# Attention steps of an adaLN block: plain transposes of scaled probabilities, rope halves swapped by DMA, values projected in every step

## What was changed

- The diagonal operand `weigh` goes. ScalarE writes the exponentials back into the PSUM scores, VectorE scales them by 1024/sum on the way to SBUF a step later, and TensorE turns them with plain transposes. The next scores of a bank wait for that scaling.
- ScalarE evacuates q and k once each, in place of two half copies; two DMAs per tensor swap the halves in SBUF, and GpSimd takes them up in the next step. GpSimd also does the key's low half, which VectorE did.
- Values are projected in every step, for a pair of heads and two token tiles, 12 matmuls of 256 columns. The turned probabilities get two buffers, and are used a step after they were turned.

The blocks below run, in this order, on SyncE (the DMAs), GpSimd, ScalarE, VectorE and TensorE; each engine works through its steps in the order shown.

```diff
+            def swap_halves(n, i, evacuated, fresh):
+                sp.wait_ge(evacuated, n + 1)
+                if not fresh:
+                    sp.wait_ge(rope_sin, n * 2 + (i - 1))
+                half = HD // 2
+                for to, of in ((0, half), (half, 0)):
+                    sp.dma_start(swapped[to:to + half, i], biased[of:of + half, i]).then_inc(swap_landed[i], 16)
...
+            def rotate(n, fresh):
+                for i, (low, cos_done) in enumerate(((q_lo, q_cos), (k_lo, k_cos))):
+                    pool.wait_ge(swap_landed[i], n * 32)
+                    if not fresh:
+                        pool.wait_ge(low, n - 1)
+                    nc.gpsimd.tensor_tensor(rotated[:, i], swapped[:, i], cos_sin[:, 1], ALU.mult).then_inc(rope_sin, 1)
+                    pool.wait_ge(rope_sin, n * 2 + (i - 1))
+                    pool.wait_ge(cos_done, n)
+                    nc.gpsimd.tensor_tensor(rotated[:, i], rotated[:, i], turned[:, i], ALU.add).then_inc(rope_done, 1)
...
-                nc.scalar.activation(swapped[0:half, i], qk_bank[i][half:HD, :], ACT.Identity,
-                                     bias=bias_qk[half:HD, i, column(h)])
-                nc.scalar.activation(swapped[half:HD, i], qk_bank[i][0:half, :], ACT.Identity,
-                                     bias=bias_qk[0:half, i, column(h)]).then_inc(done, 1)
+                    act.wait_ge(swap_landed[i], n * 32)
+                nc.scalar.activation(biased[:, i], qk_bank[i][:, :], ACT.Identity,
+                                     bias=bias_qk[:, i, column(h)]).then_inc(done, 1)
...
                     if project:
+                        evacuate(n, 0, q_psum, q_swap, h_lead + j, first and j == 0)
                     if split:
+                        split_rotated(n, 0, q_split, o)
...
+                    for use in range(2 if normalise else 0):
+                        turned_high(n, j, use, uses)
+                    if project:
+                        evacuate(n, 1, k_psum, k_swap, h_lead + j, first and j == 0)
+                    if split:
+                        split_rotated(n, 1, k_split, o)
+                    if normalise:
+                        turned_high(n, j, 2, uses)
                     if score:
+                        exponentials(n, j, 0)
+                        value_high(n, j, uses)
+                        exponentials(n, j, 1)
+                        exponentials(n, j, 2)
+                    if value:
+                        ctx_high(n, h_lag + j)
...
+            def scale_probs(n, slot):
+                dve.wait_ge(rcp_done, n - 2)
+                for qt in S_TILES:
+                    o, w = S_OFF[qt], P * (qt + 1)
+                    nc.vector.tensor_scalar(prob[:, slot, o:o + w], s_flat[:, o:o + w],
+                                            row_rcp[:, slot, qt:qt + 1], P_SCALE, ALU.mult, ALU.mult).then_inc(prob_done, 1)
...
                     if normalise:
                         invert_sums(n, 1 - j % 2)
+                        scale_probs(n, 1 - j % 2)
+                    if low_pending(first, h_lag, j):
+                        ctx_low(n - 4, h_lag + j - 1)
                     if norm:
                         norm_step(j, norm, uses)
+                    if project:
+                        times_cos(n, 0, q_swap, q_cos, h_lead + j, first and j == 0)
+                    for use in range(2 if normalise else 0):
+                        turned_low(n, j, use, uses)
+                    if score:
+                        row_maxima(n, j, 0)
+                        row_maxima(n, j, 1)
                     if project:
                         times_cos(n, 1, k_swap, k_cos, h_lead + j, first and j == 0)
+                    if score:
+                        row_maxima(n, j, 2)
+                    if normalise:
+                        turned_low(n, j, 2, uses)
...
+            def scores(n, j, fresh, bank):
...
-                        pe.wait_ge(exp_done, n * 4 - 12 + (1, 3, 4)[bank])
+                    pe.wait_ge(prob_done, n * 4 - 12 + (1, 3, 4)[bank])
...
-                        last = nc.tensor.matmul(bank[:, o:o + P], prob[:, j % 2, S_OFF[qt] + kt * P:S_OFF[qt] + (kt + 1) * P],
-                                                weigh[:, j % 2, qt], start=True, stop=True)
+                        last = nc.tensor.transpose(bank[:, o:o + P], prob[:, (j + 1) % 2, of:of + P], ident[:, :])
...
                     if project:
                         project_head(n, 0, b, h_lead + j, q_psum, q_cos, first and j == 0, norm if j == 0 else None)
                         project_head(n, 1, b, h_lead + j, k_psum, k_cos, first and j == 0, norm if j == 0 else None)
                     if norm:
                         norm_step(j, norm, uses)
+                    for use in range(2 if normalise else 0):
+                        turn_probs(n, j, use, uses)
+                    for bank in range(len(S_BANKS) if score else 0):
+                        scores(n, j, first and j == 2, bank)
+                    if normalise:
+                        turn_probs(n, j, 2, uses)
                     if score:
+                        project_values(j, *value_pair(b, h_lead, h_lag, j), uses)
                     if value:
-                        apply_values(n, j, split, j == J - 1 and project)
-                if project:
-                    project_values(b, h_lead, uses, range(1, QT))
+                        apply_values(n, j, split)
```

More of the change, by code:

```diff
@@ L41 @@
 QUADS = H // J
+PAIR = 2
 GROUP = 64
@@ L61 @@
 S_BANKS = [(3,), (2, 0), (1,)]
+S_TILES = [qt for tiles in S_BANKS for qt in tiles]
 T_OFF = {0: 0, 1: 512, 3: 896, 2: 1024}
 T_USES = [(0,), (1, 3), (2,)]
-T_WIDTH = [512, 512, 256]
 def adaln_block(nc, xT, wqkvT, bqkv, woT, bvT, bo, wfc, wproj, cT, wmod, rope, out):
@@ L115, in adaln_block @@
         tern_sign, tern_mask = zip(groups(swapped[:, :, :].rearrange("p i n -> p (i n)").bitcast(BF16)),
-                                   groups(pT_split[:, :, :].rearrange("p t n -> p (t n)").bitcast(BF16)))
+                                   groups(prob[:, 0].bitcast(BF16)))
         ident = sb("ident", [P, P], F32)
-        weigh = sb("weigh", [P, 2, QT, P], F32)
         ident_b = sb("ident_b", [P, P], BF16)
@@ L240, in batch @@
                 g = b * QUADS + QUADS
-                quad(g - 1, b, 3 * J, 2 * J, Uses(u))
-                quad(g, b + 1, 0, H - J, Uses(u + QUAD_USES))
-                out_product(b, Uses(u + 2 * QUAD_USES))
+                quad(g - 1, b, 3 * J, 2 * J, Uses(u, 1))
+                quad(g, b + 1, 0, H - J, Uses(u + QUAD_USES, 1))
+                out_product(b, Uses(u + 2 * QUAD_USES, 1))
                 u = u + turns
-                quad(g + 1, b + 1, J, 0, Uses(u + 2 * QUAD_USES), norm=second_norm(b))
-                ffn(b, Uses(u + (3 * QUAD_USES + LN_USES)))
-                quad(g + 2, b + 1, 2 * J, J, Uses(u + (3 * QUAD_USES + LN_USES + FC + MS_USES)))
+                quad(g + 1, b + 1, J, 0, Uses(u + 2 * QUAD_USES, 1), norm=second_norm(b))
+                ffn(b, Uses(u + (3 * QUAD_USES + LN_USES), 1))
+                quad(g + 2, b + 1, 2 * J, J, Uses(u + (3 * QUAD_USES + LN_USES + FC + MS_USES), 1))
             batch(0, LOOP_BASE, PIECES)
-            with eng.Fori(1, B - 1) as b:
-                batch(b, b * BATCH_USES + (LOOP_BASE + PIECES), 0)
+            if unrolled:
+                for b in range(1, B - 1):
+                    batch(b, b * BATCH_USES + (LOOP_BASE + PIECES), 0)
+            else:
+                with eng.Fori(1, B - 1) as b:
+                    batch(b, b * BATCH_USES + (LOOP_BASE + PIECES), 0)
             b, g = B - 1, B * QUADS
             u = b * BATCH_USES + LOOP_BASE + PIECES
-            quad(g - 1, b, 3 * J, 2 * J, Uses(u))
-            quad(g, B, 0, H - J, Uses(u + QUAD_USES), drain=True)
+            quad(g - 1, b, 3 * J, 2 * J, Uses(u, 1))
+            quad(g, B, 0, H - J, Uses(u + QUAD_USES, 1), drain=True)
             out_product(b, None)
-            uses = Uses(u + QUAD_USES + 3 * J)
+            uses = Uses(u + QUAD_USES + DRAIN_USES)
             for step in range(J):
@@ L289, in splits_weights, with t_width, t_cols, value_pair @@
             return isinstance(g, int) and g < QUADS - 1 and j < 3
+        def t_width(use):
+            return min(S, S_COLS - use * S)
+        def t_cols(use):
+            return slice(use * S, use * S + t_width(use))
+        def value_pair(b, h_lead, h_lag, j):
+            return (b, h_lead) if j >= PAIR else (b if h_lead else b - 1, h_lag + PAIR)
+        def low_pending(first, h_lag, j):
+            return not first and (j > 0 or h_lag > 0)
+        def turned_in_out_product(g, j):
+            return isinstance(g, int) and g == QUADS + 1 and j == 0
         def runs(first, drain, j):
@@ L319, in load_wmod, with load_ternary @@
                     .then_inc(wmod_loaded[part], 16)
+            def load_ternary(piece):
+                if piece < 2:
```

(181 more changed lines are left out.)

132 lines of the change are left out of this document (37 added, 95 removed).

## The computation

```python
h = layernorm(x) * (1 + ca) + sa                  # modulation from silu(c) @ wmod
q, k, v = heads(h @ Wq.T + bq), heads(h @ Wk.T + bk), heads(h @ Wv.T + bv)
q, k = q * cos + rotate_half(q) * sin, k * cos + rotate_half(k) * sin
weights = softmax(causal(q @ k.T / sqrt(128)))    # per head
x = x + ga * (merge(weights @ v) @ Wo.T + bo)
h = layernorm(x) * (1 + cb) + sb
h = square(relu(h @ ternary(W_fc).T))             # 1024 wide
x = x + gb * (rms_norm(h) @ ternary(W_proj).T)
```

## Baseline

| | |
|---|---|
| time, median of 3 | 909.59 us (908.92 to 913.08) |
| the profiled execution | 906.73 us, span 904.9 us |
| busy: TensorE | 821.4 us (91%) |
| ScalarE | 666.0 us (74%) |
| VectorE | 617.9 us (68%) |
| GpSimd | 556.6 us (62%) |
| mean granted TensorE clock | 0.977 of full |

### Profiler output for the unedited kernel

One profiled execution on the slowest core, in us unless ns is written; L12 is line 12 of the kernel. 1 busy time (PEld: TensorE's weight loads), 2 busy tenths in 40 slices (PEclk: granted clock), 3 DMA queues, 4 the chain that ended last, 5 costly groups with the idle time before them and its releaser, 6 DMA issues.

```text
span 904.9 us, 15510 instructions
## 1 busy us (share of the span) xinstructions
PE 821.4 (91%) x5064; PEld 500.4 (55%) x5064; DVE 617.9 (68%) x1043; ACT 666.0 (74%) x1408; POOL 556.6 (62%) x454
## 2 busy tenths in 40 slices
PE   6579898999979889999999889899999889999966
PEld 4136565667446546666646446576646536676622
DVE  4697878777776867787716867577816867775335
ACT  3768888889828789898808789698918878895236
POOL 1776868668527759686707669586806749683005
PEclk7889999999999999999999999999999999999988
DMA  6520201000100001000000001000000001000000
GB/s 210 186 71 24 70 25 47 1 1 2 47 1 1 1 1 47 2 1 1 1 1 1 1 10 39 3 2 1 1 1 2 0 1 48 1 1 1 1 1 23
DMA packets 11345, 19.92 MB, mean 22 GB/s; under 512 B 1152, under 2 KB 4224, under 8 KB 11264
## 3 DMA queue, kind: packets, MB, share of 16 engines
q1 hardware_dynamic: 11264, 18.91, 6.2%
HBM read 16.81 MB, written 2.10 MB: 21 GB/s over the span
## 4 chain that ended last, share of the span: by engine, by line
PE 53%; ACT 21%; DVE 11%; issue 8%; POOL 5%; DMA 1%; POOLq 0%; ACTq 0%; DVEq 0%; SPq 0%
PE t_bank L928 12%; PE q_bank L867 11%; PE k_bank L867 10%; PE s_bank L867 7%; PE ctx_bank L867 7%; ACT prob L532 5%; PE t_bank L867 3%; ACT swapped L486 2%; ACT swapped L488 2%; ACT pT_split L508 2%; ACT arena L582 1%; DVE v_split L665 1%; ACT arena L493 1%; POOL swapped L416 1%; DVE arena L659 1%
## 5 line engine op out<-in xcount | busy, mean ns | idle before, releaser
L423 POOL TENSOR_TENSOR rotated<-swapped,turned 128x512 f32<-128x512 f32 x128 | 176.9, 1382 | 86.3 <-issue 75.2
L416 POOL TENSOR_TENSOR swapped<-swapped,cos_sin 128x512 f32<-128x512 f32 x128 | 169.9, 1327 | 62.3 <-ACT swapped L488 61.7
L678 DVE TENSOR_TENSOR pT_split<-t_bank,pT_split 128x512 f16<-128x512 f32 (+1 forms) x192 | 115.0, 599 | 131.4 <-ACT pT_split L508 131.4
L928 PEld LDWEIGHTS t_bank<-weigh,prob 128*128 128x128 f32 x1280 | 168.4, 192 | 32.0 <-issue 10.0
L928 PE MATMUL t_bank<-weigh,prob 128*128 128x128 f32 x1280 | 178.7, 279 | 6.3 <-issue 2.8
L508 ACT ACTIVATE pT_split<-t_bank 128x512 f16<-128x512 f32 (+1 forms) x192 | 100.4, 527 | 106.4 <-PE t_bank L928 104.8
L532 ACT ACTIVATE prob<-s_bank,neg_max 128x512 f32<-128x512 f32 (+3 forms) x256 | 130.9, 520 | 16.2 <-DVE neg_max L691 16.1
L867 PE MATMUL s_bank<-k_split,q_split 128*128 128x512 f16 (+3 forms) x768 | 127.3, 302 | 10.8 <-POOL q_split L428 10.8
L867 PE MATMUL ctx_bank<-pT_split,v_split 128*128 128x512 f16 (+3 forms) x768 | 114.8, 299 | 1.9 <-DVE pT_split L678 1.9
L691 DVE TENSOR_REDUCE neg_max<-s_bank 128x1 f32<-128x512 f32 (+3 forms) x256 | 108.3, 480 | 1.4 <-PE s_bank L916 0.6
L867 PE MATMUL t_bank<-w_split,h_split 128*128 128x512 f16 x384 | 93.4, 385 | 11.5 <-DVE v_split L665 10.4
(11 more groups left out here) (128 smaller groups left out, 1278.6 us busy)
## 6 DMA issues: line engine op xcount, KB each, us to landing
residual<-in_wqkvT SPq DMA_DIRECT2D x9, 512.0 KB, 4.9
x_in<-in_xT SPq DMA_DIRECT2D x4, 512.0 KB, 4.9
arena<-in_woT SPq DMA_DIRECT2D x1, 2048.0 KB, 11.8
residual<-in_xT SPq DMA_DIRECT2D x4, 512.0 KB, 3.9
out_T<-residual SPq DMA_DIRECT2D x8, 256.0 KB, 2.2
arena<-in_wqkvT SPq DMA_DIRECT2D x3, 512.0 KB, 7.7
residual<-in_wmod SPq DMA_DIRECT2D x1, 1024.0 KB, 10.2
residual<-in_wmod SPq DMA_DIRECT2D x1, 512.0 KB, 6.0
```

What stands on the lines that cost most here:

```text
L416: nc.gpsimd.tensor_tensor(swapped[:, i], swapped[:, i], cos_sin[:, 1], ALU.mult).then_inc(rope_sin, 1)
L423: nc.gpsimd.tensor_tensor(rotated[:, j % 2, i], swapped[:, i], turned[:, i], ALU.add).then_inc(rope_done, 1)
L678: nc.vector.tensor_tensor(pT_split[:, 1, cols], bank[:, 0:w], pT_split[:, 0, cols], ALU.subtract).then_inc(t_free, 1)
L928: last = nc.tensor.matmul(bank[:, o:o + P], prob[:, j % 2, S_OFF[qt] + kt * P:S_OFF[qt] + (kt + 1) * P], weigh[:, j % 2, qt], start=True, ...
```

## Timing with the edit

The edit cost 1.8% of the run time.

| | before | after |
|---|---|---|
| time, median | 910.94 us (908.92 to 913.08, 4 runs) | 927.47 us (924.65 to 930.62, 4 runs) |
| ratio after to before | | 1.0182, 95% interval 1.0131 to 1.0233 |
| span of the profiled execution | 904.9 us | 923.1 us |
| busy: TensorE, VectorE, ScalarE, GpSimd | 821.4, 617.9, 666.0, 556.6 us | 779.6, 667.8, 565.7, 555.3 us |
| mean granted TensorE clock | 0.977 | 0.949 |

The account below looks back on a forecast made before the run. TensorE bounds the kernel before; after, the loop through PSUM sets 8.9 us a step, 0.85 less, over 64 heads 54 us and a few more at the seams: 850 us, range 812 to 893.

Parts of the forecast that it names:

- the multiplication: Whole kernel: 0.85 us gained per attention step, over 64 heads, gives 54 us, and a few more at the seams.
- The forecast for the clean step: Attention step in the clean stretch: 8.9 us after the change, 0.85 less than before.
- The loop through PSUM: Attention step: scores, last transposes, copies, exponentials, inversion, scaling and two transpose groups take 8.5 us, about 8.9 with hand-overs.
- TensorE at 8.0 to 8.5: TensorE's own work in an attention step, in us, after plain transposes save 1.2 to 1.7 us of it.
- The transposes: TensorE, each step: ten plain transposes take 0.6 to 1.1 us in place of about 2.3 for twenty weighted ones.
- The way to the other side: The loop, with ScalarE and VectorE in order, doesn't overlap: 10.2 us a step, about 938 us; chance of slower 0.08.

## Afterwards

### Why the prediction was wrong

- **Main cause.** The changed kernel is slower because the layer norm's chain (a sum on GpSimd, a ones matmul, VectorE, ScalarE) now stands ahead of the transposes on TensorE and of the copies of what they turn on VectorE and ScalarE, inside the loop from the scores of one step to those of the next, and its sum stands behind GpSimd's rope operations. With the first two norm steps moved to the end of the attention step on TensorE, VectorE and ScalarE, and nothing else, it took 893.65 us in place of 927.47; with the sums alone put ahead of GpSimd's rope operations, 903.37 us. Before, the norm stood behind the transposes, and GpSimd did its sum first: the three steps after an out product, by the starts of ScalarE's copies of the context, then ran at 10 us each, the third with half a quad's values in it, against 13.0, 12.7 and 10.2 after, each with a quarter of them.
- **The step that failed** was the multiplication: a gain per step, read in one clean stretch of 40 us, times 64 heads. Only 36 of the 64 steps, marked by the one context copy that each head has, are free of norm, FFN, out product, start and end. They gained 25.7 us, and the out products and the end 10.3 more. The start and the quads with a norm, of which the forecast said nothing, lost 19.0 + 11.4 + 17.8 us, the FFN crossings 6.0. The norm's new place could be read from the diff. It isn't the whole miss: with the norm moved the gain is 15 us, where 60 were forecast.
- **The forecast for the clean step was right in its time, and partly by luck.** 8.9 us were expected, 8.70 measured, 9.75 before. The loop through PSUM (scores, exponentials, scaling, transposes) was expected to set it, with TensorE at 8.0 to 8.5. TensorE itself fills the 8.70 us without a gap, and the loop ends with it: in a clean step the scaling is done at 598.99 us, the key projection ahead of the next transposes at 599.04. The loop has next to no slack for anything that is put into it.
- **The transposes were sized a little low.** 0.6 to 1.1 us were expected for a step's ten, 1.32 measured, 2.3 before. The lower figure came from a row of 0.06 us, which is that of the mask's bf16 matmul; the transposes are fp32. The Trainium skill, "TensorE: Matmul & The Clock Gate", section "Terms", gives transpose mode as four times faster for fp32. Here ten plain transposes cost 1.7 times less than the weighted ones: the measurement decides.
- **The way to the other side was named, with the wrong place.** The forecast said that the loop might not overlap and cost 10.2 us a step everywhere. It overlapped in clean steps and broke in the steps with a norm, and the end was on the slow side all the same.
- **The swap by DMA was not priced at all.** In the clean stretch it is off the chain of work: it lands in 2.3 us (median) and is used a step later. At the start it queues behind a 2 MB load, and the first rope product came 10.4 us after the swap's issue. With one head of that load in place of sixteen, on top of the moved norm, the time fell from 893.65 to 887.90 us.
- **The FFN crossings** were not in the forecast either. They are 6.0 us longer after, about 10 like for like, and no edit brought them back (103.9 to 105.5 us, 98.7 before). The trace shows TensorE standing 5.8 us at each: GpSimd's residual operations of the FFN come ahead of its rope operations, ScalarE waits 7.03 us for the rotated q, and the copies of the turned probabilities stand behind that. It is the same kind of loss, rare work ahead of the loop's own, but no run tested it.
- **Clock.** The granted clock was 1.00 over quads 1 and 2 before and 0.93 after, where TensorE stood for the norm; with the norm moved it was 0.96. Over the whole execution it was 0.949 in the changed kernel and 0.949 with the norm moved, so those 33.8 us didn't come with a higher mean clock. How much of the loss against before (0.977) is the clock and how much the waits themselves wasn't separated.

### What to carry to other kernels

A gain that is read in the clean stretch counts only for the steps that look like it: list the stages, count the steps of each, and read in the diff where the rare work (a norm, a load, a split, an FFN's last operations) lands in every engine's order. A pipeline that has been tightened until two chains tie has no room left for that work, so give it a place behind the loop's own instructions, and have the engine that starts its chain do so first. A small transfer that is put on a shared queue in each step has to be looked at where the large loads are, not only in the steady state.

### What the runs showed of the hardware

- Eight GpSimd instructions of 1.3 us, each put four operations (5.1 us) earlier in its queue, were worth 23 to 24 us in a kernel in which GpSimd is busy 60% of the time. In the norm step shown above, such a sum delayed TensorE, VectorE and ScalarE one after the other.
- 256 swaps of 128 KB added 33.6 MB of DMA traffic (19.92 to 53.51 MB), 26% of the DMA engines' time in the clean stretch. GpSimd's rope product took a mean of 1288 ns with them and 1327 before: by the mean, no slowdown.
- After TensorE had stood 1.95 us, and then run two transposes and twelve value matmuls, the granted clock stood at a mean of 0.57 from 499.2 to 502.1 us (1.00 from 485 to 496, ahead of the wait). Twelve context matmuls took 3.01 us there in place of 1.79 at the full clock, 1.2 us that come on top of the wait.
